# First and last attention of an eight-layer stack: loads awaited apart, q and k turned in parts, fewer zero products, the end in two tiles

## The diff under test

- The constants get a semaphore of their own, awaited in the boundaries; the first block waits for x alone and has 7 zero products for 14.
- In the first attention the loads are awaited in three groups, where they are used; the k path goes ahead of the q path, q is rotated and split in two halves of heads, and k and q are turned and copied in smaller parts, by ScalarE for the most part. v is copied by ScalarE.
- In the last attention k is split and turned in two parts, the v products and the selection of the core's own rows of x come later, among and behind the first scores.
- The head loops have no zero product. Waits for the last part of q and for v stand in head 1.
- At the end the bias opens the accumulation, and scaling, turning, projecting and copying go tile by tile.

The order and the amount of the held weights' loads stay the same. The diff, cut; `...` marks what is left out:

```diff
...
-                sp.dma_start(dst[:], core.d[name]).then_inc(loaded, 16)
-            sp.wait_ge(loaded, 64)
+                sp.dma_start(dst[:], core.d[name]).then_inc(core.constants, 16)
+            sp.wait_ge(loaded, 16)
...
-            core.keep_busy(pe, core.psum[:, 0:BANK], 14)
+            core.keep_busy(pe, core.psum[:, 0:BANK], 7)
...
+            sp.wait_ge(core.constants, 48)
...
+                pe.wait_ge(core.constants, 48)
...
+            loads = [(w_kva, "kv_a_w", "(k p) r -> p k r"), (w_qa, "q_a_w", "(k p) r -> p k r"), (w_kvb, "kv_b_w", None),
+                     (table, "rope", None), (w_qb, "q_b_w", None)]
...
+        down = ("q_a_w", "kv_a_w")
+        up = ("q_b_w", "kv_b_w", "rope")
+        DOWN, UP = 32, 48
+        arrival = lambda name: down_in if name in down else up_in if name in up else loaded
...
+        parts = lambda e, n: slice(e * n // 2, (e + 1) * n // 2)
...
+        QC = CH // QB
+        OUT, TURNED, IDLE = (YB, TB + 1), (XB, TB), SB + 1
...
+        def k_turned(e, part):
+            return flat(kT[e][rows_of[e]][:, parts(part, KCH), :]), banks(part * KB // 2, KB // 2, rows_of[e])
+
+        def q_turned(u):
+            return flat(qT[:, u * QC:(u + 1) * QC, :]), ps[:, KB + u, :]
...
+            if rope:
+                pe.wait_ge(down_in, DOWN)
+                for k in range(KC):
+                    last = pe.matmul(ps[:, YB, 0:S], w_kva[:, k, :], core.xT[:, k, :], start=k == 0, stop=k == KC - 1)
+                last.then_inc(low_ready, 1)
+                for k in range(KC):
+                    last = pe.matmul(ps[0:RQ, XB, 0:S], w_qa[:, k, :], core.xT[:, k, :], start=k == 0, stop=k == KC - 1)
+                last.then_inc(low_ready, 1)
+                pe.wait_ge(up_in, UP)
+                pe.wait_ge(low_sb, 1)
+                for t in range(TPB):
+                    last = pe.matmul(tiles(YB, 2 * NKV * HD)[:, t, :], kva[:, t * P:(t + 1) * P], w_kvb[:],
+                                     start=True, stop=True)
+                last.then_inc(k_ready, 1)
+                pe.wait_ge(low_sb, 2)
+                for t in range(TPB):
+                    last = pe.matmul(tiles(XB, D)[:, t, :], qa[:, t * P:(t + 1) * P], w_qb[:], start=True, stop=True)
+                last.then_inc(q_ready, 1)
+                core.keep_busy(pe, ps[:, TB + 1, :], 7)
+                pe.wait_ge(k_padded, 1)
+                turn_k(0)
+                turn_k(1)
+                core.keep_busy(pe, ps[:, TB + 1, :], 4)
+                pe.wait_ge(q_padded, 1)
+                turn_q(0)
+                turn_q(1)
+                pe.wait_ge(loaded, LOADED)
+                pe.wait_ge(kT_even, 2)
+                pe.wait_ge(kT_odd, 2)
+                pe.wait_ge(qT_sb, 1)
+                score(0)
+                score(1)
+                pe.wait_ge(q_padded, 2)
+                turn_q(2)
+                turn_q(3)
+                pe.wait_ge(qT_sb, 2)
+            else:
+                pe.wait_ge(loaded, LOADED)
+                pe.wait_ge(filled, ONES)
+                for t in range(TPB):
+                    last = with_bias(1, XB, core.xT, t)
+                last.then_inc(k_ready, 1)
+                pe.wait_ge(x_cut, 1)
+                with_bias(0, YB, xqT, 0).then_inc(q_ready, 1)
+                core.keep_busy(pe, ps[:, TB + 1, :], 1)
+                for part in range(2):
+                    pe.wait_ge(k_padded, part + 1)
+                    turn_k(part)
+                pe.wait_ge(q_padded, 1)
+                turn_q(0)
+                turn_q(1)
+                with_bias(2, YB, core.xT, 0)
+                pe.wait_ge(kT_even, 1)
+                pe.wait_ge(kT_odd, 1)
+                pe.wait_ge(qT_sb, 1)
+                score(0)
+                score(1)
+                with_bias(2, YB, core.xT, 1).then_inc(v_ready, 1)
+                pe.wait_ge(kT_even, 2)
+                pe.wait_ge(kT_odd, 2)
             for h in range(NH):
                 if h + 2 < NH:
                     score(h + 2)
-                core.keep_busy(pe, ps[:, YB, :], 1)
                 pe.wait_ge(probs_ready, h + 1)
+                if h == 1:
+                    pe.wait_ge(qT_sb, QB - 1)
...
                 last.then_inc(pt_ready, 1)
+                if h == 1:
+                    pe.wait_ge(qT_late, 1)
+                    pe.wait_ge(v_sb, 1)
                 if h:
                     weigh(h - 1)
             weigh(NH - 1).then_inc(o_ready, 1)
...
+            pe.wait_ge(filled, ONES)
             for t in range(NQ):
+                pe.matmul(ps[:, OUT[t], 0:D], ones[:], biases[:, len(bias_names) - 1, :], start=True, stop=False)
+            core.keep_busy(pe, ps[:, IDLE, :], 2)
+            for t in range(NQ):
+                pe.wait_ge(o_sb, t + 1)
                 for k in range(KC):
...
+                    last = pe.transpose(ps[:, TURNED[t], k * P:(k + 1) * P], o[:, t, k * P:(k + 1) * P], core.ident[:])
+                last.then_inc(ot_ready, 1)
+            core.keep_busy(pe, ps[:, IDLE, :], 1)
+            for t in range(NQ):
+                pe.wait_ge(ot_sb, t + 1)
+                for k in range(KC):
+                    last = pe.matmul(ps[:, OUT[t], 0:D], oT[:, k, t * P:(t + 1) * P], w_out[:, k, :], start=False, stop=k == KC - 1)
+                last.then_inc(out_ready, 1)
 
...
+                act.copy(kva[:], ps[:, YB, 0:S]).then_inc(low_sb, 1)
+                act.wait_ge(low_ready, 2)
+                act.copy(qa[:], ps[0:RQ, XB, 0:S]).then_inc(low_sb, 1)
...
+            if rope:
+                act.wait_ge(k_padded, 1)
+                act.copy(v[:], tiles(YB, 2 * NKV * HD).rearrange("p t (h c) -> p t h c", h=NKV)[:, :, :, HD:2 * HD]).then_inc(v_sb, 1)
+                for part in range(2):
+                    act.wait_ge(ktr_ready, part + 1)
+                    act.copy(*k_turned(1, part)).then_inc(kT_odd, 1)
+                    act.copy(*k_turned(0, part)).then_inc(kT_even, 1)
+                turned_q(0)
+                turned_q(1)
+                exponential(0)
+                turned_q(2)
+            else:
+                act.wait_ge(ktr_ready, 1)
+                act.copy(*k_turned(1, 0)).then_inc(kT_odd, 1)
+                turned_q(0)
+                act.wait_ge(ktr_ready, 2)
+                act.copy(*k_turned(1, 1)).then_inc(kT_odd, 1)
+                exponential(0)
+            for h in range(1, NH):
+                exponential(h)
+            for t in range(NQ):
+                act.wait_ge(ot_ready, t + 1)
+                act.copy(oT[:, :, t * P:(t + 1) * P], ps[:, TURNED[t], 0:D].rearrange("p (k s) -> p k s", k=KC)).then_inc(ot_sb, 1)
...
+                for e in range(2):
+                    heads, chunks = parts(e, NH), parts(e, CH)
+                    chain(rotate(lambda i: q[:, :, heads, :, i], tableq, lambda i: qrv[:, :, heads, :, i], NH // 2))
+                    dve.wait_ge(filled, Q_CLEAR)
+                    for t in range(TPB):
+                        last = split(q_rot[:, t * NH + heads.start:t * NH + heads.stop, :],
+                                     q_pad[:, t, chunks].rearrange("p j two c -> p (j two) c"), HD, 2 * HD)
+                    last.then_inc(q_padded, 1)
+                maxima(0)
+                maxima(1)
+                last_turned_q()
             else:
...
+                heads_of = lambda bank, n: tiles(bank, D, n).rearrange("p t (h c) -> p t h c", c=HD)
+                cut(xqT[:], core.xT[:, :, 0:P], core.xT[:, :, P:2 * P]).then_inc(x_cut, 1)
+                dve.wait_ge(k_ready, 1)
+                dve.wait_ge(filled, K_CLEAR)
+                for part in range(2):
+                    for t in range(TPB):
+                        last = split(heads_of(XB, TPB)[:, t, parts(part, NH), :],
+                                     k_pad[:, t, parts(part, KCH)].rearrange("p j two c -> p (j two) c"), 2 * HD, HD)
+                    last.then_inc(k_padded, 1)
                 dve.wait_ge(q_ready, 1)
...
+                dve.wait_ge(filled, Q_CLEAR)
+                chain(dve.tensor_scalar(q_rot[:], heads_of(YB, NQ)[:, 0], SC, None, ALU.mult))
+                split(q_rot[:], q_pad[:].rearrange("p t j two c -> p (t j two) c"), HD, 2 * HD).then_inc(q_padded, 1)
+                for part in range(2):
+                    dve.wait_ge(ktr_ready, part + 1)
+                    dve.tensor_copy(*k_turned(0, part)).then_inc(kT_even, 1)
+                last_turned_q()
+                maxima(0)
+                maxima(1)
                 dve.wait_ge(v_ready, 1)
...
+                dve.tensor_copy(v[:], heads_of(YB, TPB)).then_inc(v_sb, 1)
+                cut(core.x[:, 0, :], core.x[:, 0, :], core.x[:, 1, :])
             for h in range(NH):
...
+            dve.wait_ge(probs_ready, NH)
+            chain(dve.reciprocal(total[:], total[:]))
             dve.wait_ge(o_ready, 1)
...
+            for t in range(NQ):
+                dve.tensor_tensor(o[:, t, :].rearrange("p (h c) -> p h c", c=HD),
```

(141 more changed lines are left out.)

## The computation

```python
# first attention (f of layer 0); x is (4, 256, 256)
q = rope((x @ q_a_w @ q_b_w).reshape(B, S, 16, 16))
kv = (x @ kv_a_w @ kv_b_w).reshape(B, S, 4, 32)
k, v = rope(kv[..., :16]), kv[..., 16:]           # each repeated for four heads
scores = einsum('bqhd,bkhd->bhqk', q, k) * 16 ** -0.5    # causal mask
out = einsum('bhqk,bkhd->bqhd', softmax(scores), v).reshape(B, S, 256) @ out_w + out_b

# last attention (f of layer 6)
xn = rmsnorm(x)
q, k, v = xn @ wq.T + bq, xn @ wk.T + bk, xn @ wv.T + bv  # 16 heads each
out = attention(q, k, v) @ wo.T + bo                      # same scale and mask

# the other six: mixture of 16 experts, gated delta net, selective LoRA,
# attention of another kind, mixture of 8 experts, mixture of 16 experts
x = x + layernorm(f(layernorm(x)))                # for every layer
```

## The kernel as it stood

| | us |
|---|---|
| median of 3 runs (lowest, highest) | 790.52 (788.72, 791.86) |
| profiled execution, its time | 794.27 |
| its span, slowest core (all cores 777.4 to 792.3) | 792.3 |
| PE / DVE / ACT busy over the span | 732.1 / 517.6 / 377.0 |
| first block: x and constants loaded | 0 to 7.2 |
| first boundary | 7.2 to 11.4 |
| block of the first attention | 11.4 to 62.95 |
| its head loop | 31.2 to 56.1 |
| block of the last attention | 701.84 to 741.4 |
| its head loop | 719.8 to 737.1 |
| SyncE's last issue of a held weight ends | 740.16 |

### Profiler output for the unedited kernel

How to read it: one execution, slowest core, us unless ns; L and a number is a source line. 1 busy time by engine, 2 the same in 40 slices (tenths; PEclk the granted TensorE clock), 3 DMA queues, 4 the chain that set the end, 5 groups by cost and what they waited for, 6 DMA issues and landing times. The chain is left out here.

```text
span 792.3 us, 17962 instructions; the slowest of 8 cores (777.4 to 792.3 us)
## 1 busy us (share of the span) xinstructions
PE 732.1 (92%) x7329; PEld 591.4 (75%) x7329; DVE 517.6 (65%) x1092; ACT 377.0 (48%) x832; POOL 131.4 (17%) x119
## 2 busy tenths in 40 slices
PE   7897999879999999999999997878899999899997
PEld 3684999456887888888888864734489999847685
DVE  1664998676686878778785323573378888666433
ACT  1543665335556566575655122430167676435231
POOL 2000000192225425150521102000000000020000
PEclk8999999889999999999999599898989999999999
DMA  2004672420110101110000003111236666169400
GB/s 51 1 1 134 147 177 57 142 63 5 59 56 8 63 22 63 42 63 22 22 3 22 1 22 119 46 41 33 102 97 192 182 186 184 58 164 260 147 1 7
DMA packets 54411, 60.76 MB, mean 77 GB/s; under 512 B 8389, under 2 KB 43834, under 8 KB 54202
## 3 DMA queue, kind: packets, MB, share of 16 engines
q1 hardware_dynamic: 54330, 59.62, 25.7%
HBM read 59.48 MB, written 0.13 MB: 75 GB/s over the span
## 5 line engine op out<-in xcount | busy, mean ns | idle before, releaser
L97 PE MATMUL psum<-blank 128*128 128x512 bf16 x349 | 104.4, 431 | 20.4 <-PEq L120 8.4
L97 PEld LDWEIGHTS psum<-blank 128*128 128x128 bf16 x349 | 35.7, 110 | 66.7 <-issue 36.1
L272 POOL TENSOR_TENSOR b_rstd<-b_ve,minus_half 128x2 f32<-128x2 f32 (+1 forms) x18 | 12.5, 697 | 421.0 <-DVE b_ve L222 419.2
L2417 DVE SCALAR_TENSOR_TENSOR dh_conv<-psum,dh_w,dh_conv 128x255 f32<-128x255 f32 (+2 forms) x144 | 60.1, 474 | 10.9 <-ACT dh_conv L2047 10.0
L531 PE MATMUL psum<-m_x_h,m_w_h 128*128 128x256 f32 x308 | 63.3, 287 | 0.0
L602 ACT ACTIVATE m_silu<-psum 128x256 f32<-128x256 f32 (+1 forms) x104 | 36.8, 355 | 55.4 <-PE psum L531 55.1
L531 PE MATMUL psum<-m_x_l,m_w_h 128*128 128x256 f32 x308 | 62.0, 283 | 0.0
L531 PE MATMUL psum<-m_x_h,m_w_l 128*128 128x256 f32 x308 | 62.0, 283 | 0.0
L531 PEld LDWEIGHTS psum<-m_x_h,m_w_h 128*128 128x128 f32 x308 | 48.2, 192 | 1.5 <-issue 0.3
L549 PE MATMUL psum<-m_w_h 128*128 128x256 f32 (+1 forms) x170 | 45.3, 296 | 3.5 <-DVE m_w_l L704 3.2
L531 PEld LDWEIGHTS psum<-m_x_l,m_w_h 128*128 128x128 f32 x308 | 48.0, 192 | 0.0
(11 more groups left out here) (419 smaller groups left out, 1758.6 us busy)
## 6 DMA issues: line engine op xcount, KB each, us to landing
m_w<-in_ffn SPq DMA_DIRECT2D x50, 384.0 KB, 3.9
m_w_all<-in_ffn SPq DMA_DIRECT2D x25, 256.0 KB, 4.2
m7w_w_all<-in_ffn SPq DMA_DIRECT2D x25, 256.0 KB, 3.9
dh_w<-in_w_head SPq DMA_DIRECT2D x8, 780.0 KB, 4.2
dh_w_gate<-in_w_gatehead SPq DMA_DIRECT2D x8, 384.0 KB, 3.2
dh_w_out<-in_w_ohead SPq DMA_DIRECT2D x8, 384.0 KB, 3.1
m_w_down<-in_ffn SPq DMA_DIRECT2D x19, 128.0 KB, 3.4
m7w_w_down<-in_ffn SPq DMA_DIRECT2D x19, 128.0 KB, 4.0
```

The source lines that it names most:

```text
L97: pe.matmul(bank, self.blank[:, 0:P], self.blank[:], start=True, stop=True)
L272: pool.tensor_tensor(rstd[:], ve[:], core.minus_half[:, 0:nt], ALU.pow).then_inc(pow_out, 1)
L2417: last = dve.scalar_tensor_tensor(dst, src, tap_of(g, m, c, TAPS - 1 - back), dst, ALU.mult, ALU.add)
```

## Forecast, written ahead of the run

The first attention was taken as bound by waits before its head loop and TensorE inside it, the last by SyncE's issues. 790.5 - 14.2 (first) - 0.8 (last) = 775.5 us, given as 776, range 771 to 783.

## Timing with the edit

Faster: a run takes 1.4% less time than it did.

| | changed | before |
|---|---|---|
| median (lowest to highest) of 4 runs each, us | 779.27 (775.39 to 782.42) | 789.62 (788.13 to 791.86) |
| profiled execution, its time | 779.09 | 794.27 |
| its slowest core's span | 777.0 (core 6) | 792.3 (core 5) |
| median of the eight cores' spans | 773.8 | 779.7 |
| mean granted clock of the cores | 0.945 to 0.970 | 0.958 to 0.979 |

The ratio is 0.9862, 95% interval 0.9832 to 0.9891: faster by 1.4%, 10.9 us of 789.62.

The account below looks back on a forecast made before the run.

Parts of the forecast that it names:

- 14.2 us gained in the first attention: Opening and first attention: 7.2 us at the k chain, 2.3 from halves and copies, 3.2 in the loop, 1.5 at the end.
- two terms of the sum: First attention: k chain starting 7.2 us sooner, and the end in two tiles taking 1.5 us off its 7 us.
- Handling q in halves and copying k sooner: First attention, before the head loop: q in halves and copies of k moved ahead give an estimated 2.3 us more.
- The head loop without zero products: First attention's head loop: one zero product costs 0.23 us per head; sixteen give at most 3.7 us, 3.2 taken.
- the way to 797 us: First attention's head loop: without zero products TensorE's clock falls, 1.3 us per head doubles, adding 21 us; slower was given 0.02.
- the start of the k chain, 7.2 us: First attention's opening: at the high clock k is ready near 13 us, against a chain start at 20.36, 7.2 us sooner.
- 1.5 us at the first attention's end: First attention's end: working in two tiles takes an estimated 1.5 us off its 7 us.
- the last attention gives nothing: Last attention: SyncE's issues of held weights aren't moved, so about 0.8 us is gained and the rest turns into waiting.
- 7.7 predicted: Last attention's own chains: shorter by some 4.5 us before the head loop, 2.5 in it and 0.7 behind.
- The chance for faster, 0.94: Whole kernel: faster by over 0.5% 0.94, within 0.5% 0.04, slower by over 0.5% 0.02.

## Afterwards

### Why the prediction was right, and where it missed

Predicted were 776 us, in a range of 771 to 783, with 14.2 us gained in the first attention and 0.8 in the last. Measured are 779.27, a ratio of 0.9862 (0.9832 to 0.9891), 10.9 us. Where the time goes was right; two terms of the sum were too large.

**The main cause: the first attention ends 10.5 us sooner.** In the medians of the eight cores the boundary behind it starts at 49.2 us for 59.7. With the last attention put back to its old form the kernel took 777.18 and 778.35 us (the kernel before 789.48 to 795.76 on that chip), no more than with the whole change.

That 10.5 lies so near the measured 10.9 is in part chance. The 10.9 is the slowest core's, and which core is slowest hangs on layers that the change leaves alone: the third took from 358.4 to 371.7 us on the cores before. The median core's span shrank by 5.9 us only in the profiled executions. The second layer took 1.6 us longer, the third 1.1, the last attention 0.6 and the last layer 1.0, the fourth 1.0 less (medians of the cores, which needn't add up). The prediction left the other layers out of its sum. For the last layer the runs show what it was: it took 46.2 or 46.3 us where the clock was high throughout and 46.9 to 47.9 on the six cores where the clock was low at its start.

**What the first attention's gain is made of.** The opening is 4.3 us: with it alone on the kernel before, that boundary starts at 55.5 us, and the kernel is 0.9965 (0.9931 to 0.9998) of its time. The k path ahead of the q path starts the k chain another 0.8 us sooner (11.9 for 12.7 us with the opening alone). Handling q in halves and copying k sooner gives 2.6 us between the start of the k chain and the first maximum (2.3 predicted). The head loop without zero products gives 2.8 us (3.2 predicted); with them back in it, it takes 2.9 us more. The clock didn't fall in that loop, so the way to 797 us wasn't taken: TensorE's granted clock was 0.97 over 21.0 to 44.0 us on the slowest core.

**The term that was mis-sized: the start of the k chain, 7.2 us.** The prediction set the row of the slowest core, 20.36 us, against an estimate of 13. The chain came even sooner, at 11.9, but on five of eight cores it had started at 16.6 to 17.2 before, as the granted clock had fallen on the other three alone. The median gain is 5.2 us. With the opening alone on the kernel before the clock fell there on no core. The profiled core shows what a low clock cost once more than the others, not what every core pays.

**The term that wasn't there: 1.5 us at the first attention's end.** The stretch from the scaling of the heads' result to the next boundary took 6.4 us on every core before; changed it takes 6.2 on five cores and 7.9 on three. The granted clock now falls to 1.2 GHz during that end on all eight cores. On the slowest core, where it falls as the end begins (0.59 over 44.0 to 50.4 us), the bias and zero products put ahead of the transposes hold them back: the first half of the result was ready about 43.0 us, the transposes start at 45.2. With zero products back in the head loop ahead, three cores kept the high level, and on them the same code took 4.9 us, 1.6 less than before the change. So the end in two tiles is worth what was predicted at the high clock, and the clock took it. The Trainium skill (TensorE: Matmul & The Clock Gate, Part 1: The HAM clock gate) says that throttled is the default state and that activity releases it. The runs bear that out in part: three of eight cores kept the high level with the zero products and one of 40 without them, but five of the eight fell in spite of them.

**The step that held: the last attention gives nothing, for SyncE has to issue the held weights.** Its block took 40.3 us before and 40.9 changed, for a predicted gain of 0.8. Its own work did shorten, from 39.25 to 32.15 us between SyncE's first issue and its result on cores whose clock stayed high, 7.1 us for 7.7 predicted. On four cores of the changed kernel the result is there 32 to 33 us into the block, and the core waits 7 to 8 us more. With the last 20 of the 62 transfers issued a block later, seven of eight cores took 32.4 to 33.4 us for the block.

**What the prediction lacked: the clock fell in the last attention's head loop.** The prediction named such a fall in the first attention's loop, at 21 us, as the way to a slower kernel. It came in the last, on four of eight cores: a head takes 1.52 us for 0.83 (0.56 of the full clock over 698.2 to 722.0 us on the slowest core, TensorE busy 23.24 of 23.80 us), and they end their attention after 41 us. As SyncE needs 39 to 41 us anyway, their blocks ended 0 to 2.7 us later for it. Once SyncE is out of the way a core pays for the whole fall: with the 20 late issues alone the one core that fell took 42.0 us and was the slowest of its execution; with a zero product per head as well, all eight took 33.9 to 34.8 us, and the kernel is 0.9762 (0.9707 to 0.9816) of the one before. The kernel with the late issues alone, at 0.9818 (0.9738 to 0.9898), isn't told apart from it in time. The Trainium skill (TensorE: Matmul & The Clock Gate, Part 1: The HAM clock gate) warns that records of the clock can be unreliable and want a cross-check; here the head's pace, 1.52 us for 0.83, agrees with them.

The chance for faster, 0.94, was sound: the waits of the opening and the 16 zero products of the loop, both in series with the rest, gave 8.0 us in the medians (5.2 and 2.8).

Open: without zero products in the last loop the clock fell for long on 5 of 24 cores (4, 1 and 0 of 8 in three kernels), with them in the new loop on 0 of 16. That points to the zero products but is few, and they don't rule a fall out: in the old form of the last attention, which has one per head, the clock fell at the start of the loop on 5 of 24 cores (3, 1 and 1 of 8) and came back after 2.8 to 6.9 us of it. What starts the fall on one core and not on another wasn't isolated. The second layer took 80.9 us for 79.3 in the median, and 78.8 with the last attention put back to its old form; why is open.

### What to carry to other kernels

Before giving work in a block a price, look at which engine ends the block: here one that only issues transfers, 62 of them in 39 to 41 us, ate 6 to 7 us of shorter compute until 20 of them were moved. Read a stage's duration from all cores and not from the slowest, as the profile's page holds the clock dips of that core. Zero products are cheap where another limit hides them and may be what keeps the clock, though that isn't shown beyond the counts above: take them out stage by stage and look at the granted clock of every core, in the stage behind as well.

### What wasn't expected of the hardware

- TensorE stayed at the 1.2 GHz level for 16.5 to 18.6 us inside a loop on four cores of the changed kernel; on one of them it was busy for 23.24 of 23.80 us, with 1.52 us per head. Being busy didn't bring the high level back.
- The same program on eight cores, with the same work, split: in the changed kernel's last attention four cores ran the loop (first to last copy of turned probabilities) in 12.5 us and four in 19.5 to 20.4.
- SyncE's 62 issues took 37 to 42 us in the kernels here, with the DMA engines busy 0.87 to 0.92 of that time on average; with 20 of them taken out its part took 24 to 29 us, about in proportion (39.4 us x 42/62 = 26.7 by the changed kernel, 26.8 measured in the median).
- A wait behind SyncE costs again in the next stage. With the zero products in the last head loop and all 62 issues in its block, the cores waited 4.3 to 7.1 us at its end, the clock fell on all eight, and the last layer took 47.9 us in the median. With 20 issues moved out as well nothing was waited for, the clock fell on one core of eight, and it took 46.3.
